# The second experts' input rows are scattered into expert order during attention, instead of gathered during the expert matmuls

**Trace summary.** One profiled execution on the slowest core, in us unless ns is written; L12 is line 12 of the kernel. 1 busy time (PEld: TensorE's weight loads), 2 busy tenths in 40 slices (PEclk: granted clock), 3 DMA queues, 4 the chain that ended last, 5 costly groups with the idle time before them and its releaser, 6 DMA issues.

```text
span 770.4 us, 11389 instructions
## 1 busy us (share of the span) xinstructions
PE 570.6 (74%) x3040; PEld 441.7 (57%) x3041; DVE 332.5 (43%) x965; ACT 272.9 (35%) x703; POOL 395.0 (51%) x394
## 2 busy tenths in 40 slices
PE   5999989899672699998467587657877777787700
PEld 2746557476462376666256386645866666676700
DVE  2254594865663244433377879650111111111126
ACT  2433353440011132332457665402333333333306
POOL 3135453845445133435431725325777777777755
PEclk9999999999895699999587877686999999999965
DMA  8950000000242111110300010001211221111166
GB/s 329 333 190 1 1 1 4 25 27 29 109 179 64 48 51 49 52 42 23 109 2 0 28 29 28 27 1 31 68 47 60 65 71 53 60 54 39 39 167 174
DMA packets 49402, 52.17 MB, mean 68 GB/s; under 512 B 6690, under 2 KB 42283, under 8 KB 48338
## 3 DMA queue, kind: packets, MB, share of 16 engines
q1 hardware_dynamic: 41906, 39.12, 16.5%
q0 software_dynamic: 7456, 12.56, 5.1%
HBM read 35.36 MB, written 19.02 MB: 71 GB/s over the span
## 4 chain that ended last, share of the span: by engine, by line
PE 42%; issue 17%; DVE 13%; POOL 11%; DMA 10%; ACT 5%; POOLq 1%; SPq 1%; ACTq 0%; DVEq 0%
DMA got<-x_d,index 7%; PE bank L629 6%; PE bank L494 5%; PE bank L643 5%; POOL back L1575 3%; PE bank L475 3%; PE bank L699 3%; PE bank L763 2%; POOL got L1564 2%; PE bank L578 2%; PE bank L636 2%; POOL x_slots L1509 2%; PE bank L787 2%; DVE acc L832 2%; DVE prod L844 1%
## 5 line engine op out<-in xcount | busy, mean ns | idle before, releaser
L1575 POOL DMA_INDIRECT back<-kspec,back x120 | 119.3, 994 | 98.8 <-DVE kspec L1025 64.9
L1191 DVE TENSOR_SCALAR kspec<-bank,conv 128x128 f32<-128x128 f32 x80 | 28.1, 351 | 186.6 <-PE bank L796 186.6
L1564 POOL DMA_INDIRECT got<-x_d,index x80 | 82.6, 1032 | 42.3 <-ACT index L1408 24.0
L796 PE MATMUL bank<-spec,folded 128*128 128x128 f32 x640 | 84.5, 276 | 0.0
L796 PEld LDWEIGHTS bank<-spec,folded 128*128 128x128 f32 x640 | 81.3, 193 | 2.1
L787 PE MATMUL bank<-km_b,spec 128*128 128x256 f32 x320 | 79.4, 393 | 1.1 <-ACT km_b L1418 1.1
L1424 ACT ACTIVATE folded<-bank 128x512 f32<-128x512 f32 x80 | 47.8, 597 | 58.2 <-PE bank L787 58.2
L494 PE MATMUL bank<-dft,spec 128*128 128x256 f32 x256 | 61.5, 393 | 9.3 <-POOL spec L1480 9.1
L787 PEld LDWEIGHTS bank<-km_b,spec 128*128 128x128 f32 x320 | 59.9, 197 | 8.8 <-issue 0.9
L475 PE MATMUL bank<-eo,dft 128*128 128x512 f32 x128 | 59.3, 608 | 2.8 <-DVE conv L856 2.1
L494 PEld LDWEIGHTS bank<-dft,spec 128*128 128x128 f32 x256 | 49.2, 197 | 19.6 <-POOL spec L1480 10.3
(11 more groups left out here) (209 smaller groups left out, 1055.7 us busy)
## 6 DMA issues: line engine op xcount, KB each, us to landing
back<-zeros SPq DMA_DIRECT2D x1, 4096.0 KB, 16.8
zs<-back SPq DMA_DIRECT2D x6, 512.0 KB, 7.2
gated<-x_slots SPq DMA_DIRECT2D x40, 66.0 KB, 1.8
km_b<-in_kernel_dft SPq DMA_DIRECT2D x3, 768.0 KB, 8.9
res_rows<-in_x SPq DMA_DIRECT2D x1, 2048.0 KB, 22.9
km_b<-in_b SPq DMA_DIRECT2D x1, 2048.0 KB, 14.6
prod<-in_w SPq DMA_DIRECT2D x1, 2048.0 KB, 7.5
dft<-in_w SPq DMA_DIRECT2D x1, 2048.0 KB, 7.7
```

Source lines behind the costliest of these rows:

```text
L796: ins = nc.tensor.matmul(bank[2 + k][:, 0:D], hid1[:, a, c, k * P:(k + 1) * P], proj[:, u, c, :], start=(c == 0), stop=(c == HC - 1))
L1191: nc.vector.tensor_scalar(y[:, q, u, :], bank[2 + u][:, 0:D], share[:, ds(n * 2 + u, 1)], None, ALU.mult).then_inc(s["y4"], 1)
L1564: nc.gpsimd.indirect_dma_start(out=got[:, a, u, :], out_offset=None, in_=src, in_offset=bass.IndirectOffsetOnAxis(ap=index[:, r, u:u + 1], ...
L1575: nc.gpsimd.indirect_dma_start(out=dst, out_offset=bass.IndirectOffsetOnAxis(ap=back[:, q, u:u + 1], axis=0), in_=y[:, buffer, u, :], in_o ...
```

**Timings so far.**

| | us |
|---|---|
| median of 3 executions | 773.49 |
| lowest, highest | 769.69, 774.69 |
| the profiled execution | 773.01 |
| its span in the trace | 770.4 |
| busy in the span: TensorE matmuls | 570.6 |
| VectorE | 332.5 |
| ScalarE | 272.9 |
| GpSimd | 395.0 |

**Reference program.**

```python
logits = xf @ w_g
topv, topi = jax.lax.top_k(logits, 2)
probs = softmax over the two chosen logits
capacity = int(TOP_K * CAP_FACTOR * N / N_EXP)          # 1280
mask = one_hot(swapaxes(topi, 0, 1), N_EXP)             # first choices of all tokens, then second ones
rank = cumsum(mask.reshape(TOP_K * N, N_EXP), axis=0).reshape(TOP_K, N, N_EXP) - 1
mask = mask * (rank < capacity)
...
exp_batches = einsum('nec,nd->ecd', sec_mask, xf)       # rows in expert order
h = gelu(einsum('ecd,edh->ech', exp_batches, c_fc))
exp_out = einsum('ech,ehd->ecd', h, c_proj)
out = einsum('nec,ecd->nd', cb, exp_out)                # weighted, back in token order
```

**Change tried.** The gathers, their index lists and the arithmetic that built the lists are gone (`match3`, `filing3`, `file3`, and the vector operations on the lists). Instead each group's finished rows, with token number and weight beside them (528 bytes a row), are scattered during attention to their slots in DRAM: first choices into `first3`, counted up from the start of an expert's range, second choices into `second3`, counted down from its end. That makes 16 indirect scatters for each group of 8 tiles, which stand first in GpSimd's round, one round after the group's routing. Both arrays are filled with blank rows early in the kernel. Once all 64 scatters have landed, the sync engine loads each turn's slots from both arrays with two plain transfers, and VectorE merges them in two operations, `second * mask + first`, the mask saying which slots lie past the expert's first choices. The number and the weight come along in the row, so the index of the results' scatter and the factor are read from there. The rings of rows and of results are five turns deep, of which the results' ring was four before. The zeroing of `back1` moves behind other early loads on the same queue.

```diff
 TILES1 = CT * E
 
-SCATTERED4 = (("scat4a", 0), ("scat4b", 0), ("scat2a", 16 * TILES0 // 2), ("scat2b", 16 * TILES0 // 2))
+SCATTERED4 = (("scat4a", 0), ("scat4b", 0), ("scat4c", 0), ("scat2a", 16 * TILES0 // 2),
+              ("scat2b", 16 * TILES0 // 2))
+RING4 = len(SCATTERED4)
+TURNS4 = TILES1 // 2
...
-        x3_d = nc.dram_tensor("x3_d", (N, D), F32).ap()
+        first3 = nc.dram_tensor("first3", (E * CAP, ROW), F32).ap()
+        second3 = nc.dram_tensor("second3", (E * CAP, ROW), F32).ap()
         x1_slots = nc.dram_tensor("x1_slots", ((NO_TILE + 1) * P, ROW), F32).ap()
...
+            sp.wait_ge(s["const_set"], 1)
+            for k, dst in enumerate((second3, first3)):
+                sp.dma_start(dst.rearrange("(p n r) c -> p n (r c)", p=P, r=2),
+                             blank[:, k, :, :].rearrange("p r c -> p (r c)").unsqueeze(1)
+                             .to_broadcast([P, E * CAP // (2 * P), 2 * ROW])).then_inc(s["st_fill"], 16)
...
-            x3_v = x3_d.rearrange("(t p) d -> p t d", p=P)
-            with sp.Fori(0, GROUPS) as i:
-                sp.wait_ge(s["keep3"], (i + 1) * GB)
-                sp.dma_start(x3_v[:, ds(i * GT, GT), :], res[:, ds(i * GT, GT), :]).then_inc(s["st_x3"], 16)
-
-            with sp.Fori(1, E // 2) as i:
-                for u in range(2):
-                    sp.wait_ge(s["down4"], i * (2 * PAIRS) - (1 - u) * PAIRS)
-                    expert_weights(u, i * 2 + u)
+            def rows_in4(n):
+
+                slot = n % RING4
+                if n >= RING4:
+                    sp.wait_ge(s["rows_t4"], n - RING4 + 1)
+                    sp.wait_ge(s["y4"], (n - RING4 + 1) * 2)
+                    sp.wait_ge(s["back4"], n - RING4 + 1)
+                if n >= 2:
+                    sp.wait_ge(s["merge4"], (n - 1) * 2)
+                for to, src in ((rows4[:, slot], first3), (rows4b[:, n % 2], second3)):
+                    sp.dma_start(to, src[n * 2 * P:(n + 1) * 2 * P, :].rearrange("(p u) c -> p u c", u=2)) \
+                        .then_inc(s["row4" + "abcde"[slot]], 16)
+
+            sp.wait_ge(s["scat3a"], 256 * GROUPS // 2)
+            sp.wait_ge(s["scat3b"], 256 * GROUPS // 2)
+            for n in range(TURNS4):
+                rows_in4(n)
+                e = (n - 3) // PAIRS
+                if (n - 3) % PAIRS == 0 and 1 <= e < E - 1:
+                    sp.wait_ge(s["down4"], e * PAIRS)
+                    expert_weights((e + 1) % 2, e + 1)
 
...
-            def file3(i):
+            def total3(i):
 
                 if i == GROUPS - 1:
                     pe.wait_ge(s["cum3"], GROUPS * 2 + 1)
                     pe.wait_ge(s["xt3"], B)
                     nc.tensor.matmul(bank[5][:, 0:E], ones[:], cum[:, 0, :], start=True, stop=True) \
                         .then_inc(s["total"], 1)
-                pe.wait_ge(s["hot_lane3"], i + 1)
-                for k in range(2):
-                    if i == GROUPS - 1 and k == 1:
-                        pe.wait_ge(s["filing3_last"], 1)
-                    else:
-                        pe.wait_ge(s["filing3"], i * 2 + k + 1)
-                    for m in range(GT):
-                        ins = nc.tensor.matmul(lists4[k], hot_lane[:, k, m, :],
-                                               filing[:, k, m].rearrange("p a c -> p (a c)"),
-                                               start=False, stop=True, skip_group_check=True)
-                ins.then_inc(s["filed3"], 1)
-
-            nc.tensor.matmul(bank[4][:, 0:2 * 2 * TILES1], zeros[:], wqkv[:, 0:2 * 2 * TILES1],
-                             start=True, stop=True)
+
             pipeline3((1, qkv3), (0, norm3_out), (1, queries_out), (0, logits3), (1, key_values), (0, ranks3),
-                      (1, attend), (2, norm2_out), (-1, file3))
+                      (1, attend), (2, norm2_out), (-1, total3))
...
-            def pair_transposes(n, a, k):
-                pe.wait_ge(s[("gath4a", "gath4b")[a]], (k + 1) * 32)
+            def pair_transposes(n, a, slot):
+                pe.wait_ge(s["merge4"], (n + 1) * 2)
                 wait(pe, s["x4"], n - 1)
                 for u in range(2):
-                    ins = nc.tensor.transpose(bank[6 + a][:, u * P:(u + 1) * P], got[:, a, u, :], ident[:])
+                    ins = nc.tensor.transpose(bank[6 + a][:, u * P:(u + 1) * P], rows4[:, slot, u, 0:D], ident[:])
                 ins.then_inc(s["rows_t4"], 1)
...
                 v.wait_ge(s["rank3"], i + 1)
-                nc.vector.tensor_tensor(flat, bank[3][:, GT * E:3 * GT * E].rearrange("p (t e) -> p t e", e=E),
-                                        both(first_slot3[:]), ALU.add).then_inc(s["slot3"], 1)
+                nc.vector.tensor_tensor(pick[:, 0], ranks_of[0], over_tiles(base3[:, 0, :]), ALU.add)
+                nc.vector.scalar_tensor_tensor(out=pick[:, 1], in0=ranks_of[1], scalar=-1.0,
+                                               in1=over_tiles(base3[:, 1, :]), op0=ALU.mult, op1=ALU.add)
+                nc.vector.tensor_scalar(over[:].rearrange("p k t e -> p (k t e)"), bank[3][:, GT * E:3 * GT * E],
+                                        float(CAP), float(FAR), ALU.is_ge, ALU.mult).then_inc(s["slot3"], 1)
...
                 v.wait_ge(s["place3"], i * 2 + 1)
                 nc.vector.reduce_sum(posf[:].rearrange("p k t -> p (k t)"), flat, X).then_inc(s["place3"], 1)
+                if i >= 2:
+                    v.wait_ge(s[("scat3a", "scat3b")[i % 2]], 256)
+                v.wait_ge(s["rt3"], i * 11 + 11)
+                nc.vector.reciprocal(share3[i % 2], diff[:]).then_inc(s["weight3"], 1)
                 v.wait_ge(s["place3"], i * 2 + 2)
...
+                nc.vector.tensor_copy(pos3[:, i % 2], posf[:]).then_inc(s["pos3"], 1)
                 v.wait_ge(s["weight3"], i * 2 + 1)
-                nc.vector.tensor_tensor(weights[:, 1, :], weights[:, 0, :], best[:], ALU.mult) \
-                    .then_inc(s["weight3"], 1)
-
-            def match3(i):
-
-                v.wait_ge(s["column3"], i + 1)
-                wait(v, s["filed3"], i)
-                for k in range(2):
-                    nc.vector.tensor_tensor(
-                        hot_col[:, k], col_no[:, k].rearrange("p e c -> p (e c)").unsqueeze(1)
-                        .to_broadcast([P, GT, TILES1]),
-                        column[:, k, :].unsqueeze(2).to_broadcast([P, GT, TILES1]), ALU.is_equal) \
-                        .then_inc(s["hot_col3"], 1)
-                for k in range(2):
-                    ins = nc.vector.tensor_tensor(hot_lane[:, k],
-                                                  lane_no[:, k, :].unsqueeze(1).to_broadcast([P, GT, P]),
-                                                  lane[:, k, :].unsqueeze(2).to_broadcast([P, GT, P]), ALU.is_equal)
-                ins.then_inc(s["hot_lane3"], 1)
-                if i == GROUPS - 1:
-                    v.wait_ge(s["hot_col3"], GROUPS * 2)
-                    file_choice(nc.vector, 1, i, "filing3_last")
+                nc.vector.tensor_tensor(res_rows[:, i * GT:(i + 1) * GT, D + 1:D + 2].rearrange("p t a -> p (t a)"),
+                                        share3[i % 2], best[:], ALU.mult).then_inc(s["weight3"], 1)
 
...
-            pipeline3((0, shifts3), (1, bias3), (-1, match3), (2, stats2), (1, inverses), (0, route3), (2, shifts2),
+            pipeline3((0, shifts3), (1, bias3), (2, stats2), (1, inverses), (0, route3), (2, shifts2),
                       (1, weights3), (0, place3), (1, sums3))
...
-            v.wait_ge(s["filed3"], GROUPS)
-            for k, dst in enumerate((first_4, filing[:, 0, 0])):
-                then(nc.vector.tensor_tensor(dst[:], lists4[k].rearrange("p (a c) -> p a c", a=2),
-                                             mask4[:, k, :].unsqueeze(1).to_broadcast([P, 2, TILES1]), ALU.mult), "first4")
...
+            nc.vector.tensor_copy(counts[:, 0, :], bank[5][:, 0:E]).then_inc(s["first4"], 1)
+            v.wait_ge(s["first4"], 1)
+            nc.vector.tensor_tensor(mask4[:], slot_no[:], counts[:, 0, :].unsqueeze(2).to_broadcast([P, E, CT]),
+                                    ALU.is_ge).then_inc(s["first4"], 1)
+            v.wait_ge(s["first4"], 2)
+            masks = mask4[:].rearrange("p e c -> p (e c)")
+
+            def merge4(n, b, slot, k):
+
+                v.wait_ge(s["row4" + "abcde"[slot]], (k + 1) * 32)
+                for u in range(2):
+                    nc.vector.scalar_tensor_tensor(
+                        out=rows4[:, slot, u, 0:D + 2], in0=rows4b[:, b, u, 0:D + 2],
+                        scalar=masks[:, ds(n * 2 + u, 1)], in1=rows4[:, slot, u, 0:D + 2],
+                        op0=ALU.mult, op1=ALU.add).then_inc(s["merge4"], 1)
+
+            def turn4(i, p, left):
+                n, k = i * (2 * PAIRS) + p, i * 2 + p // RING4
+                if left >= 2:
+                    merge4(n + 2, p % 2, (p + 2) % RING4, i * 2 + (p + 2) // RING4)
```

(176 more changed lines are left out.)

77 lines of the change are left out of this document (25 added, 52 removed).

**After the run.**

| | before | changed |
|---|---|---|
| median, us | 774.09 | 732.57 |
| lowest, highest | 769.69, 775.80 | 731.2, 735.2 |
| executions | 4 | 4 |
| the profiled execution's span | 770.4 | 729.5 |

What follows compares the result with a forecast made beforehand. GpSimd's four indirect transfers a turn were taken to bound the second experts, then TensorE. From 773.5 us, 42 us came off there and 20 us were added in attention: 751 us, between 737 and 767.

Steps and rivals of the forecast that it cites:

- Two terms of the sum: Second experts 42 us shorter, and their start about 20 us later because of scatters in attention.
- What the turn shrinks to: Second experts: without gathers TensorE limits each turn at about 4.1 us, so 40 turns take about 165 us, not 207.
- up to 0.67 us for two transposes: Second experts: TensorE's two transposes take up to 0.67 us of each turn of about 4.1 us.
- The two longer terms: Second experts, each turn on TensorE: eight up matmuls take 1.73 us, sixteen down ones 1.8 us.
- What attention pays: Attention: scatters hold GpSimd ahead of its other work, so the second experts start about 20 us later.
- 8 in the first round with scatters: Attention, round 1: sums and products wait for sixteen scatters; VectorE saves about 7 us; net delay 8 us.
- 10 in the second: Attention, the round after the first with scatters: products wait for scatters again, a delay of 10 us.
- about 2 behind the last: End of attention: new work before the first transpose nearly matches the old; the three delays add up to about 20 us.
- 21 us of scatters, 2 us to land, a load and a merge: After attention's last round: the new work that stands before the second experts' first transpose.
- its 21 us for the old work: After attention's last round, kernel before: filing, lists and first gather take about 21 us before the first transpose.
- The warning in the prediction: Second experts' turns stall to about 4.7 us, attention loses 25 us more: 800 us; slower by over 1% had 0.09.

**Why the time fell by 41 us and not by 22.**

The prediction was 751 us, 737 to 767. The direction and the mechanism of the gain were right. Two terms of the sum were mis-sized, and the gain came out at 22 us, about half of what was measured.

**The main cause.** Before the change GpSimd issued two gathers and two scatters in each of the 40 turns of the second experts, at 1.3 us each, and these 5.3 us were the turn. Without the gathers TensorE is the limit. With the gathers alone taken out of the kernel before, and plain loads by the sync engine in their place, the turn fell to 3.74 us and the kernel from 771.96 to 715.31 us. With two gathers a turn that nobody waits for put back into the changed kernel, the turn rose to 5.29 us again and the kernel to 794.59 us. The prediction said this, and it held. Measured one by one, the gathers had cost the kernel 57 us. The Trainium skill, page "DMA: Bandwidth & Descriptors", section "SWDGE vs HWDGE vs iDMA", describes transfers issued from GpSimd as ones whose descriptors a program on that engine computes, and those of the sync engine as generated in hardware. The runs agree: the same number of rows cost GpSimd 2.6 us a turn as gathers and nothing as plain loads.

**What the turn shrinks to: the step that missed.** The prediction put the turn at 4.1 us: 1.73 for the up matmuls, 1.8 for the down ones, "up to 0.67 us for two transposes", and small gaps. It should have been 3.74. The two longer terms were right to 0.02 us. The transposes take 0.22 us of TensorE's time: 0.67 was read from the first pair of the stage in the kernel before, after TensorE had stood idle for 7.73 us, at a granted clock of 0.50. At that level (1.2 GHz) the eight up matmuls take 3.77 us as well, against 1.73 at a granted clock of 1.00 (2.4 GHz). And there are no gaps to speak of: TensorE is busy in 150.99 of 151.57 us. The second experts were predicted to shorten by 42 us and shortened by 55.2 (206.8 to 151.6): 13 us of the 18 that the prediction is off by. The Trainium skill, page "TensorE: Matmul & The Clock Gate", section "Part 1: The HAM clock gate (the "warmup" mystery)", has TensorE's clock set by how busy the engine has been recently. The rows agree with that: in the changed kernel the eight up matmuls take 3.77 us at a granted clock of 0.50 right after 27 us of waiting, and 1.73 us in the steady run of turns.

**What attention pays: the smaller step that missed.** The prediction put it at 20 us: 8 in the first round with scatters, 10 in the second, about 2 behind the last. Measured were 14.9 us for the first up matmul of the second experts (540.7 against 525.8 us). Counted from the first sums of attention it is 14.4: 13.7 by the time the last group's places are known (141.8 us after the first sums against 128.1), and 0.7 behind them. So 5 us too much was charged. The two rounds did hold the work up: counted from the first sums, GpSimd's products of the second one end 20.9 us later (116.8 instead of 95.9), against 18 predicted. But the prediction carried the whole delay on to the last group's places, and 7.2 us of it were made up on the way there: from the end of those products to the places it is 25.0 us instead of 32.2. That is not the missing list arithmetic, for with the scatters left out too it is 31.6 us. VectorE began the third group's routing 11.5 us ahead of the products' end, and in the kernel before 5.3 us behind it: work that had followed the products was done while they waited.

Behind the last group's places the 0.7 us came near the predicted 2 partly by luck. The prediction set 21 us of scatters, 2 us to land, a load and a merge against 21 us of filing, lists and first gather, and entered only about 2 us, though by its own items a load and a merge stood on top. And its 21 us for the old work are what lies between the start of the last one-hot matrices and the first transpose (503.8 to 524.6 us). From the last group's places to the first transpose it had been 26.4 us, and is 27.0 now. The two slips nearly cancel.

With the scatters left out of the changed kernel, and its experts on blank rows, the first up matmul comes 125.9 us after the first sums, against 155.7 in the kernel before and 170.1 in the changed one. So what the change took out of attention was worth 30 us, and the scatters cost 44. The small difference that the prediction had to size is the difference of these two.

**Where the scatters stand.** The prediction saw the delays come from the products that wait behind sixteen scatters. With the scatters moved behind sums and products, the kernel took 722.79 us, and the stretch from the first sums to the first up matmul was 7.5 us shorter. So 7.5 of the 44 us are the place. The larger part, 36.7 us, is GpSimd's time itself: 64 transfers at 1.28 us are 82 us, put on a stretch that takes 67.4 us without them, and with GpSimd free for 57 us of it.

**The ledger.** In medians, the gathers alone out: 771.96 to 715.31. The list arithmetic out as well, plain loads of both arrays and merges in: 686.16. The 64 scatters in: 732.57. So 80 gathers had cost the kernel 57 us (54 of them in the second experts), and the 64 scatters that replace them cost it 46 (44 in attention). The net gain is these 10 us and the 29 of the arithmetic (the first figures are from one comparison, the 732.57 from another, in which the kernel before took 774.09 us).

The warning in the prediction, that loads and merges could stretch TensorE's turns to 4.7 us, did not come true: VectorE was busy 47.79 of 151.57 us with merges and results, and the DMA engines 38%.

**What to carry to other kernels.**

An indirect transfer of 128 rows cost the engine that issues it about 1.3 us here, whoever waited for it: count such transfers for each turn of a loop, multiply, and compare with the turn, even where the chain of waits names the landing of the data. When a bound is taken away, size the next engine's turn from rows in the middle of a stage, at the clock that the stage will have, and not from its first instructions. When work moves to another stage, price there what goes and what comes separately, since two wrong sizes can hide in one small difference, and do not carry a delay on to the end of the stage before asking what the other engines can do meanwhile. Keep moved transfers behind whatever other engines wait for; that was worth 7.5 us here.

**What the runs showed of the hardware.**

- TensorE kept a granted clock of 0.99 over 151.6 us in which it was busy 99.6% of the time (150.99 of 151.57) with 32-bit matmuls. In attention, with TensorE waiting for GpSimd, it was 0.61 over the stretch of 114.3 us with the scatters, against 0.74 over the 99.6 us before and 0.74 over the 67.4 us without scatters. The first up matmuls after the 27 us of waiting ran at a granted clock of 0.50 (3.77 us for eight), the next eight at 1.00.
- Among other scatters, a scatter of 128 rows of 528 bytes took GpSimd 0.97 us, the same as one of 128 rows of 512 bytes (0.97). A gather took 1.03 us, and a scatter in turns with gathers 1.00 to 1.01 us. Where GpSimd waits for nothing else, the idle time between two of them is 0.30 or 0.31 us.
- The two blank fills of 5280 KB each, written early in the kernel, do not show at the start of attention: it comes between 367.8 and 370.6 us in four kernels with them, and at 370.1 and 371.1 us in two without.
